# K split into fp16 parts in SBUF and transposed by DMA, norm weights multiplied in by GpSimd

**Profile.** The page is one execution under the profiler, slowest core; times in us unless marked ns, Lnnn a source line. Parts: engine busy times, 40 slices in busy tenths (PEclk is TensorE's granted clock), DMA queues, the critical chain, the costliest instruction groups (busy, mean ns, idle before and its releaser), DMA issues.

```text
span 490.0 us, 8642 instructions
## 1 busy us (share of the span) xinstructions
PE 454.3 (93%) x2129; PEld 204.8 (42%) x2129; DVE 404.5 (83%) x970; ACT 261.5 (53%) x562; POOL 252.1 (51%) x326
## 2 busy tenths in 40 slices
PE   4799999998889999999999999999999999796994
PEld 1255555444334444444444444444444444333442
DVE  5976664467888999999889999989999989887687
ACT  1344453357555665666666566566665666643211
POOL 5733332236656565566666656656555665643110
PEclk9999999999989999999999999999999999988898
DMA  7961002003998998899979888888788896665302
GB/s 239 361 205 54 0 7 79 1 1 83 176 172 161 164 179 165 173 176 176 183 173 172 159 174 173 177 176 173 167 169 174 165 179 127 121 117 107 65 1 86
DMA packets 180518, 68.70 MB, mean 140 GB/s; under 512 B 167632, under 2 KB 167760, under 8 KB 180368
## 3 DMA queue, kind: packets, MB, share of 16 engines
q1 hardware_dynamic: 180496, 68.45, 66.5%
HBM read 26.22 MB, written 1.05 MB: 56 GB/s over the span
## 4 chain that ended last, share of the span: by engine, by line
DVE 37%; PE 25%; issue 21%; ACT 10%; POOL 3%; DMA 1%; DVEq 1%; ACTq 1%; POOLq 0%; SPq 0%
DVE stage L943 15%; DVE ring L938 9%; PE scores L324 7%; PE o_proj L460 4%; PE o_proj L324 4%; PE pv L324 3%; ACT stage L678 3%; ACT w_parts L600 3%; ACT attnT L690 3%; DVE w_parts L772 2%; DVE inv_total L931 2%; PE q_proj L324 2%; PE scores L428 2%; DVE acc L954 1%; DVE total L928 1%
## 5 line engine op out<-in xcount | busy, mean ns | idle before, releaser
L1190 POOL TENSOR_SCALAR stage<-ring,inv_total 128x512 f16<-128x512 f32 x128 | 96.7, 755 | 139.5 <-DVE inv_total L931 139.5
L683 ACT ACTIVATE ring<-ring,neg_max 128x512 f32<-128x512 f32 x128 | 92.3, 721 | 134.2 <-DVE neg_max L938 134.0
L943 DVE SCALAR_TENSOR_TENSOR stage<-ring,inv_total,stage 128x512 f16<-128x512 f32 x128 | 106.8, 834 | 14.1 <-POOL stage L1190 14.1
L428 PE MATMUL scores<-kT,qT 128*128 (+1 forms) x384 | 103.6, 381 | 2.1 <-DVE normed L792 2.1
L460 PE MATMUL o_proj<-w_parts,attnT 128*128 128x512 f16 x384 | 93.2, 395 | 10.4 <-DVE attnT L772 9.1
L938 DVE CUSTOM_DVE_ANT_0 ring<-scores,mask 128x512 f32<-128x512 f32 x128 | 88.0, 687 | 13.5 <-PE scores L428 8.8
L444 PE MATMUL pv<-ctx_mem,vals 128*128 128x512 f16 x384 | 93.0, 379 | 1.7 <-DMA ctx_mem<-stage 1.7
L1135 POOL TENSOR_TENSOR w_parts<-stage,w_parts 128x512 f16<-128x512 f32 (+1 forms) x68 | 78.7, 1157 | 1.0 <-issue 1.0
L460 PEld LDWEIGHTS o_proj<-w_parts,attnT 128*128 128x128 f16 x384 | 36.3, 101 | 66.6 <-DVE attnT L772 19.8
L428 PEld LDWEIGHTS scores<-kT,qT 128*128 128x128 f16 x384 | 37.6, 98 | 47.2 <-DVE normed L792 2.4
L444 PEld LDWEIGHTS pv<-ctx_mem,vals 128*128 (+1 forms) x384 | 37.4, 98 | 47.1 <-issue 2.4
(11 more groups left out here) (98 smaller groups left out, 503.1 us busy)
## 6 DMA issues: line engine op xcount, KB each, us to landing
stage<-in_wq SPq DMA_DIRECT2D x36, 256.0 KB, 3.6
stage<-in_wo SPq DMA_DIRECT2D x32, 256.0 KB, 3.7
stage<-in_wk SPq DMA_DIRECT2D x8, 256.0 KB, 6.2
ctx_mem<-stage SPq DMA_TRANSPOSE x128, 3.3
stage<-in_wv SPq DMA_DIRECT2D x4, 256.0 KB, 5.4
ring<-in_wv SPq DMA_DIRECT2D x4, 256.0 KB, 7.6
acc<-in_x SPq DMA_DIRECT2D x1, 1024.0 KB, 10.1
stage<-in_ctx SPq DMA_DIRECT2D x1, 1024.0 KB, 5.2
```

The source lines that it names most:

```text
L428: last = nc.tensor.matmul(S[h][:], qT[:, tt, a, h * P:(h + 1) * P], kT[:, s, b * TB:(b + 1) * TB, ds(g, 1), :].rearrange("p t o k -> p t ( ...
L683: nc.scalar.activation(ring[:, h], ring[:, h], ACT.Exp, bias=neg_max[:, h:h + 1], scale=-1.0, accum_out=total[:, h:h + 1]).then_inc(exp_re ...
L943: nc.vector.scalar_tensor_tensor(probs[:, h, LO], ring[:, h], inv_total[:, h:h + 1], probs[:, h, HI], ALU.mult, ALU.subtract).then_inc(p_l ...
L1190: nc.gpsimd.tensor_scalar(probs[:, h, HI], ring[:, h], inv_total[:, h:h + 1], 1.0, ALU.mult, ALU.mult).then_inc(p_hi, 1)
```

**Starting point.**

| what | before |
|---|---|
| time, median of 3 | 491.25 us |
| the profiled execution: time, span | 491.9 us, 490.0 us |
| busy TensorE, VectorE, ScalarE, GpSimd | 454.3, 404.5, 261.5, 252.1 us |
| 37 to 45 us: busy TensorE, VectorE, ScalarE, GpSimd | 8.00, 5.12, 2.78, 1.81 of 8.00 us |
| 37 to 45 us: granted clock, DMA share | 1.00, 0.19 |
| 110 to 130 us: busy TensorE, VectorE, DMA share | 16.56, 16.44 of 20.00 us, 0.53 |

**Task.**

```python
def rmsnorm(x, w, eps=1e-5):
    return w * (x * rsqrt(mean(x * x, axis=-1) + eps))
h = layernorm(x)
q = rmsnorm((h @ q_proj_w.T).reshape(B, Q, 32, 128).transpose(0, 2, 1, 3), q_norm_w)
k = (ctx @ k_proj_w.T).reshape(B, KV, 8, 128).transpose(0, 2, 1, 3)
v = (ctx @ v_proj_w.T).reshape(B, KV, 8, 128).transpose(0, 2, 1, 3)
k = rmsnorm(repeat(k, 4, axis=1), k_norm_w); v = repeat(v, 4, axis=1)
attn = softmax(einsum('bhqd,bhkd->bhqk', q, k) / sqrt(128) + mask)
x = x + (attn @ v).transpose(0, 2, 1, 3).reshape(B, Q, 4096) @ o_proj_w.T
h = layernorm(x)
dots = softmax(h @ centroids.T / 0.1) > 0.01
x = x + where(any(dots, 1)[:, None] & any(dots, 0)[assignments][None, :], h @ weight.T + bias, 0)
```

**Patch.** K, once scaled by `k_norm`, is multiplied in SBUF by the row of norm weights on GpSimd (`k_weight`), split there into `k_parts` (which lie in half of the softmax's buffer `ring`), and each part is transposed into `kT` by DMA (`turn_k`). `k_turn` and its PSUM reads are gone. In the passes the casts of K stand behind those of V on ScalarE and VectorE. `attnT` moves into free staging space.

```diff
@@ buffers
+        attnT = stage[:, WK1, 2 * N:3 * N].bitcast(F16).rearrange("p (s n) -> p s n", s=2)
-        TR = S[2:4]
+        k_parts = ring[:, 2:4].bitcast(F16).rearrange("p b (s n) -> p b s n", s=2)
@@ sync: the norm weights are loaded as rows on every partition; K is transposed
+            sp.dma_start(qk_w[:, 0], qw_d.partition_broadcast(P)).then_inc(norm_w_loaded, 16)
+            sp.dma_start(qk_w[:, 1], kw_d.partition_broadcast(P)).then_inc(norm_w_loaded, 16)
...
             load_weights(stage[:, WO_STAGE], wo_d[0].rearrange("p h n -> p (h n)"), wo_loaded)
+            def turn_k(t, half):
+                sp.wait_ge(k_lo, HALVES * t + half + 1)
+                for s in (HI, LO):
+                    sp.dma_start_transpose(kT[:, s, t, half * GH:(half + 1) * GH], k_parts[:, half, s]
+                                           ).then_inc(kT_landed[half], 16)
+            for t in range(LN_TILES):
+                for half in range(HALVES):
+                    turn_k(t, half)
             sp.wait_ge(wq_lo, C)
             load_weights(stage[:, WQ_STAGE], wq_d[1], wq_loaded)
+            for t in range(LN_TILES, T):
+                for half in range(HALVES):
+                    turn_k(t, half)
@@ tensor
             with pe.Fori(1, LN_TILES) as t:
                 k_proj(t, 0)
-                k_turn(t - 1, 1)
                 v_proj(t, 0)
                 k_proj(t, 1)
-                k_turn(t, 0)
                 x_turn(t - 1)
                 v_proj(t, 1)
...
-                else:
-                    pe.wait_ge(k_lo, NK - 3 + h)
+                if isinstance(i, int) and i in (0, R * QB):
+                    for landed in kT_landed:
+                        pe.wait_ge(landed, 2 * 16 * TB * (1 + i // (R * QB)))
@@ scalar
             def k_part(t, half):
-                act.wait_ge(kT_done, HALVES * t + half + 1)
-                nc.scalar.activation(kT[:, HI, ...], TR[half][:], ACT.Copy, scale=qk_w[:, 3:4]).then_inc(k_hi, 1)
+                turned = held(act, 2 * 16 * t)
+                act.wait_ge(k_weighted, HALVES * t + half + 1)
+                if isinstance(t, int) and t == 0:
+                    act.wait_ge(wv_lo[1], C)
+                else:
+                    act.wait_ge(kT_landed[half], turned)
+                nc.scalar.copy(k_parts[:, half, HI], normed[:, half]).then_inc(k_hi, 1)
             with act.Fori(1, LN_TILES) as t:
                 k_square(t, 0)
+                v_part(t, 0)
                 k_part(t - 1, 1)
-                v_part(t, 0)
                 w_scale(WQ_STAGE, t - 1, wq_scaled)
                 k_square(t, 1)
-                k_part(t, 0)
                 x_part(t - 1, QTB, xT_done, t)
...
                 v_part(t, 1)
+                k_part(t, 0)
@@ vector
             def k_low(t, half):
                 dve.wait_ge(k_hi, HALVES * t + half + 1)
-                low_part(at(LO), TR[half][:], qk_w[:, 3:4], at(HI)).then_inc(k_lo, 1)
+                nc.vector.tensor_tensor(k_parts[:, half, LO], normed[:, half], k_parts[:, half, HI],
+                                        ALU.subtract).then_inc(k_lo, 1)
-            nc.vector.tensor_tensor(qk_w[:, 2:3], qk_w[:, 0:1], qk_w[:, 1:2], ALU.mult).then_inc(qk_w_step, 1)
-            nc.vector.tensor_scalar(qk_w[:, 3:4], qk_w[:, 2:3], -K_SCALE, None, ALU.mult).then_inc(qk_w_ready, 1)
+            nc.vector.scalar_tensor_tensor(qk_w[:, 0], qk_w[:, 0], -K_SCALE, qk_w[:, 1],
+                                           ALU.mult, ALU.mult).then_inc(qk_w_ready, 1)
             with dve.Fori(1, LN_TILES) as t:
                 k_sum(t, 0)
                 nc.vector.bn_stats(ln_stats[:, 0], row(acc, tt)).then_inc(ln_step, 1)
-                k_low(t - 1, 1)
...
                 v_low(t, 0)
+                k_low(t - 1, 1)
                 dve.wait_ge(ln_rstd_ready, t)
                 nc.vector.tensor_scalar(ring[:, 0], row(acc, tt), ...).then_inc(xn_ready, 1)
                 k_sum(t, 1)
-                k_low(t, 0)
                 k_norm(t, 1)
...
                 v_low(t, 1)
+                k_low(t, 0)
...
             def mask_max(i, tt, h):
+                if isinstance(i, int) and i in (2, 3):
+                    dve.wait_ge(kT_landed[i - 2], 2 * 16 * T)
@@ gpsimd
+            def k_weight(t, half):
+                normalised = held(pool, HALVES * t + half + 1)
+                pool.wait_ge(qk_w_ready, 1)
+                pool.wait_ge(k_normed, normalised)
+                rows = normed[:, half].rearrange("p (h d) -> p h d", h=R)
+                nc.gpsimd.tensor_tensor(rows, rows, qk_w[:, 0].unsqueeze(1).to_broadcast([P, R, HEAD]),
+                                        ALU.mult).then_inc(k_weighted, 1)
             with pool.Fori(1, LN_TILES) as t:
                 inv_rms(0, k_ss, k_eps, k_rms, HALVES * t)
...
+                k_weight(t, 0)
                 inv_rms(1, k_ss, k_eps, k_rms, HALVES * t + 1)
+                k_weight(t, 1)
                 w_low(q_slot[0], WQ_STAGE, t - 1, wq_hi, t, wq_lo)
             with pool.Fori(LN_TILES, T) as t:
                 inv_rms(0, k_ss, k_eps, k_rms, HALVES * t)
+                k_weight(t, 0)
                 inv_rms(2, q_ss, q_eps, q_rms, t - LN_TILES)
                 inv_rms(1, k_ss, k_eps, k_rms, HALVES * t + 1)
+                k_weight(t, 1)
```

More of the change, by code:

```diff
@@ L122, in build @@
         ring_block = ring[:].rearrange("p h n -> p (h n)")
-        attnT = sb("attnT", [P, 2, N], F16)
         squares = sb("squares", [P, 2, N], F32)
@@ L133, in build @@
         inv_total = sb("inv_total", [P, R], F32)
-        qk_w = sb("qk_w", [P, 4], F32)
+        qk_w = sb("qk_w", [P, 2, HEAD], F32)
         ln_stats = sb("ln_stats", [P, TT, 6], F32)
@@ L188, in build @@
         ident_zeroed, ident_ready, consts_ready = sem("ident_zeroed"), sem("ident_ready"), sem("consts_ready")
-        mask_ready, qk_w_step, qk_w_ready = sem("mask_ready"), sem("qk_w_step"), sem("qk_w_ready")
+        mask_ready, qk_w_ready = sem("mask_ready"), sem("qk_w_ready")
         cluster_ready, one_hot_ready = sem("cluster_ready"), sem("one_hot_ready")
@@ L193, in build @@
         xn_ready, xT_done, xT_hi, xT_lo = sem("xn_ready"), sem("xT_done"), sem("xT_hi"), sem("xT_lo")
-        k_proj_done, v_proj_done, kT_done = sem("k_proj_done"), sem("v_proj_done"), sem("kT_done")
+        k_proj_done, v_proj_done, k_weighted = sem("k_proj_done"), sem("v_proj_done"), sem("k_weighted")
         k_sq, k_ss, k_eps, k_rms = sem("k_sq"), sem("k_ss"), sem("k_eps"), sem("k_rms")
@@ L201, in build @@
         q_normed, q_hi, q_lo = sem("q_normed"), sem("q_hi"), sem("q_lo")
+        kT_landed = [sem(f"kT_landed{h}") for h in range(HALVES)]
         q_landed = [sem(f"q_landed{tt}") for tt in range(TT)]
@@ L240, in _ @@
             load_weights(stage[:, WK0], wk_d[0], wk_loaded[0])
-            sp.dma_start(qk_w[:, 0:1], qw_d).then_inc(norm_w_loaded, 16)
-            sp.dma_start(qk_w[:, 1:2], kw_d).then_inc(norm_w_loaded, 16)
+            sp.dma_start(qk_w[:, 0], qw_d.partition_broadcast(P)).then_inc(norm_w_loaded, 16)
+            sp.dma_start(qk_w[:, 1], kw_d.partition_broadcast(P)).then_inc(norm_w_loaded, 16)
             load_weights(stage[:, WV0], wv_d[0], wv_loaded[0])
@@ L348, in v_proj @@
                         wv_lo[half] if isinstance(t, int) else None).then_inc(v_proj_done, 1)
[L350 to L355, removed]
             def x_turn(tt):
@@ L367, in _ @@
             k_proj(0, 1)
-            k_turn(0, 0)
             v_proj(0, 1)
@@ L401, in _ @@
             k_proj(T - 1, 0)
-            k_turn(T - 2, 1)
             first_q_proj(2)
             k_proj(T - 1, 1)
-            k_turn(T - 1, 0)
             def q_proj(v, tt, q, parity):
@@ L480, in group @@
                             first_q_turn(2)
-                        if first_group and (tt, h) == (0, 1):
-                            k_turn(T - 1, 1)
                         if first_group and (tt, h) == (0, 2):
@@ L581, in k_part @@
             def k_part(t, half):
-                act.wait_ge(kT_done, HALVES * t + half + 1)
-                nc.scalar.activation(kT[:, HI, ds(t, 1), half * GH:(half + 1) * GH].rearrange("p o g k -> p (o g k)"),
-                                     TR[half][:], ACT.Copy, scale=qk_w[:, 3:4]).then_inc(k_hi, 1)
+                turned = held(act, 2 * 16 * t)
[5 more added lines that the diff above has]
+                nc.scalar.copy(k_parts[:, half, HI], normed[:, half]).then_inc(k_hi, 1)
             def v_part(t, half):
@@ L609, in _ @@
             k_square(0, 1)
-            act.wait_ge(qk_w_ready, 1)
-            k_part(0, 0)
             act.wait_ge(ctx_loaded[2], 16)
@@ L614, in _ @@
                 split_ctx(k, k)
+            k_part(0, 0)
             v_part(0, 1)
@@ L649, in _ @@
                 k_square(t, 0)
-                k_part(t - 1, 1)
                 first_q_square(t - LN_TILES)
                 v_part(t, 0)
+                k_part(t - 1, 1)
                 k_square(t, 1)
+                v_part(t, 1)
```

(19 more changed lines are left out.)

**After the run.** Change in run time: +2.3%.

The kernel got slower: 502.99 us (median of 4 runs, 500.47 to 503.64) against 491.27 us (490.73 to 491.47), a ratio of 1.0231 with a 95% interval of 1.0193 to 1.0269. The profiled execution took 502.34 us, with a span of 500.2 us.

What follows compares the result with a forecast made beforehand. The prediction took TensorE to bound the K/V projection loop and VectorE to pace the prologue. Its sum was 491.25 - 1.76 - 0.4 + 3.4 + 0.3 = 492.8 us, range 489.3 to 495.8 us.

Steps and rivals of the forecast that it cites:

- TensorE's transposes of K are on the path and 0.88 us a pass comes back in the two passes without layer norm: K/V projection loop, passes 5 and 6: removing two `k_turn` of 0.44 us a pass gains 1.76 us in all.
- The layer-norm passes lose 0.85 us each, as a VectorE operation is held up by the multiply and the turn of x waits for it: Four layer-norm passes: GpSimd's multiply holds up `k_low`, so x's turn starts some 0.85 us later; 3.4 us lost.
- The prediction's way to a faster kernel: Layer-norm passes: `k_low` starts just before the multiply, x isn't held, passes keep their length; 489.4 us; faster by over 0.2%: 0.25.
- The DMA transposes of K should land in time: DMA transposes of K: expected in time, no term in the sum; first ones behind the weight loads named as a risk.
- The other risk: Start of softmax: the last DMA transposes of K might not land before its third row block; no size given.
- The prologue gains 0.4 us: Prologue, paced by VectorE: two tiny weight operations traded for one, a gain of some 0.4 us.
- The end of the loop costs 0.3 us, as the multiply stands ahead of the last query's inverse rms: End of the loop, GpSimd: tile 7's multiply eats the turn saved there and costs about 0.3 us more.

**Why the prediction was wrong.**

The prediction said 492.8 us, slower by 1.5, in a range of 489.3 to 495.8. The direction was right; the kernel took 502.99 us against 491.27. By softmax's third row block it was to be 1.5 us late and was 10.8. Of the 9.3 us between, 4.9 lie in the second layer-norm pass, where the DMA transposes were priced at nothing, 2.9 in the prologue, and 1.6 at the end of the loop and the start of the scores.

**The main cause** is the multiply by the norm weights on GpSimd: with it left out the kernel was 1.0041 times the time before instead of 1.0231, which is 9.3 us of the 11.7 lost. The second cause is that the first DMA transposes of K land late behind the loads: issuing tile 0's ahead of them, with the multiply kept, gave 1.0131, some 4.9 us less. Both edits together gave 0.9988, level with the kernel before. Counted from there, the multiply costs 7.0 us and the late transposes 2.6; whether the two causes overlap is open, as the difference is within the noise.

**TensorE's transposes of K are on the path and 0.88 us a pass comes back in the two passes without layer norm: nearly right.** Predicted -1.76 us, found -1.44: the passes took 13.70 and 13.38 us instead of 14.26. Without the multiply both took 13.39 or less.

**The layer-norm passes lose 0.85 us each, as a VectorE operation is held up by the multiply and the turn of x waits for it: right in mechanism, near in size, wrong in the operation.** The passes that were not also hit by the transposes lost 0.90, 0.60 and 0.61 us. That pass 1 came so near is luck: with tile 0's transposes issued ahead of the loads it began 0.37 us earlier and lost 1.73 us, as its rows of x came no earlier. Not `k_low` was held but the operation after it: `k_low` began 0.08 us before the multiply and took its usual 0.68 us, while the rows of x began 0.5 us after it and took 1.49 us instead of 0.54. The prediction's way to a faster kernel, that `k_low` starts just before the multiply, thus came true in its order, but x was held all the same. With the transposes ahead in both, moving the multiply behind the rows of x brought passes 2 to 4 from 12.27 to 11.5 us, and leaving it out to 11.3, so in these passes it was mostly the overlap that cost. The Trainium skill's page "SBUF — State Buffer", section "Who interferes with whom", says that the two engines share a port pair which one instruction holds whole, the other blocking, and that the one that issues first gets it. These rows agree in which of the two is held, in both orders, since the multiply itself took 1.72 us where it began just behind `k_low` and 1.27 where nothing held it; but the rows of x ended 0.29 us after the multiply, in less than their own 0.54 us, so the hold did not last to its recorded end.

**"The DMA transposes of K should land in time": this step failed.** It was named as a risk, but priced at zero. The queue's transposes stand behind the loads issued before them (3 MB by the sizes of the profile); K's first part was ready at 26.7 us, its transposes were issued at 36.9 and landed up to 6.8 us later. So ScalarE waited 3.91 us, and the turn of x 3.72. Then the granted clock fell to 0.55 and the next projection took 4.99 us instead of 2.75. Pass 2 lost 5.72 us, where 0.85 was expected; with tile 0's transposes ahead of the loads it lost 0.60. The other risk, the last transposes before softmax's third row block, did not come: those it needs had landed by 125.8 us, and it began at 127.36, held by the scores.

**The prologue gains 0.4 us: wrong in sign, +2.49 us.** The prediction priced the smaller weight operation and not the first multiply, which runs beside VectorE's splits: four weight splits took 3.93 us instead of 2.86. The granted clock was down too (0.76 in 20 to 27 us, 1.00 before), which seems to have cost nothing in the end: with the transposes ahead of the loads it stayed at 1.00, pass 1 began 0.37 us earlier and took 0.83 us longer. The second multiply holds up a context split within pass 1 (1.45 us instead of 0.68), and with it the loads behind. Without the multiply pass 1 began at 25.72 and 25.13 us, against 24.44 before, so 0.7 to 1.3 us has another origin. The weights' row loads, now 64 KB each instead of 0.5, stand ahead of the V weights, whose median landing went from 5.4 to 6.4 us; that they are the cause wasn't tried.

**The end of the loop costs 0.3 us, as the multiply stands ahead of the last query's inverse rms: right in mechanism, too small.** From tile 7's K projection to the second head's scores it was 12.95 us against 12.14, and 12.18 without the multiply. This stretch is a chain through GpSimd's inverse rms, and the multiply stands in it:

```profile
115.24 1.28 POOL L1159 TENSOR_TENSOR normed<-normed,qk_w 128x512 f32<-128x512 f32 x1 [0.87 <-DVE normed L795]
...
116.89 1.01 POOL L1151 TENSOR_TENSOR rms<-ss_eps,neg_half 128x4 f32<-128x4 f32 x1
...
117.93 0.69 DVE L795 TENSOR_TENSOR ring<-q_proj,rms 128x512 f32<-128x512 f32 x1 [2.24 <-POOL rms L1151]
...
121.47 1.46 PE L430 MATMUL scores<-kT,qT 128*128 128x512 f16 x3 [2.14 <-DVE normed L795]
...
122.72 3.81 PE L416 MATMUL q_proj<-w_parts,xT 128*128 128x512 f16 x12
```

This is the timeline after the change: 0.87 us of wait for K's rows and 1.28 us of multiply come before the inverse rms that the query needs, and VectorE waits 2.24 us for it. Then scores and query projection ran at a lower granted clock (0.66 in 121.4 to 126.4 us), 3.81 us for one that took 2.75, and the third row block of softmax came another 1.13 us late. The lower clock there can't be put down to the multiply: it came without it too, and not with both edits.

**What to carry to other kernels.**

A GpSimd operation with two SBUF operands had two prices here besides its own time: the VectorE operations that start while it runs, and what stands behind it in GpSimd's queue. Ask of each where it starts and what VectorE starts next; a different order alone gave 0.8 us back in three of the four layer-norm passes, and cost 0.7 in a later one. The DMAs added to a loaded queue were issued and landed behind all that stood before them: place the first one by what the queue holds at that time, not by its median landing, and price a wait of TensorE together with the slower clock that may follow.

**What the runs showed of the hardware.**

A VectorE operation needs no second SBUF tensor to be held. The rows of x are one fp32 tensor with two scalars per partition, and took 1.49 us beside the multiply, 0.54 without. The Trainium skill's page "SBUF — State Buffer", section "Who interferes with whom", counts such an operation among those that may contend, when its operands allow a 2-port mode; the trace agrees.

The issues of K's transposes by their rows (times from issue to landing):

```profile
kT<-ring SPq DMA_TRANSPOSE x32, 2.5
```

The median is 2.5 us, but the first, behind the loads, took 6.8. The issue itself took SyncE 1.19 to 1.58 us each, 32 times. The page "DMA: Bandwidth & Descriptors" of the Trainium skill, section "Queues, rings and completion order", says that each DMA engine takes descriptors in ring order; the late landing behind the loads agrees.

TensorE's clock fell after idle times of some 2 to 4 us, and not in every case: in the kernel without the multiply the query projection at the start of the scores took 5.02 us instead of 2.75 (granted clock 0.54), behind a wait of 2.13 us; in the one with both edits it took 2.75 (granted clock 1.00) behind the same 2.13 us. That profiled execution without the multiply took 497.84 us where the median was 494.88.
